# Lengths of element 0 by themselves, expert weights ahead of the roots, and an earlier division, in an audio tower on eight cores

## The chip, the cores and the metric

The kernel runs on all 8 cores of one Trainium2 chip (two dies of four cores). The batch of 32 is divided: each core computes 4 batch elements and no data passes between cores. The time of a run is the device time of the slowest core, in microseconds (us). Engines are called TensorE (PE), VectorE (DVE), ScalarE (ACT), GpSimd (POOL) and SyncE (SP, which issues DMAs).

## The reference

x is (32, 375, 64). For each element of the batch:

- Token selection: scores are x times a vector; the 187 best of 375 tokens are gathered in order of score, each multiplied by the sigmoid of its score.
- Attention with 8 heads of 8 channels over the layer-normed tokens. Queries and keys are each divided by their length, `q / max(|q|, 1e-12)`, logits are scaled by a factor per head, a bias from a small network over the log distance is added, softmax, values, projection, and the tokens are added back.
- A mixture of 8 experts: layer norms, a router that takes the 2 best experts, a gelu network of width 128 for every expert, the weighted sum, added to the tokens.

The output is (32, 187, 64) in f32.

## The kernel before

The program is written out by hand: each engine has a list of calls in a fixed order, and semaphores tie the lists together. An engine runs its list strictly in order, so a call that waits holds everything behind it. The tokens of an element lie in two tiles of 94 and 93 rows.

One element b goes through these steps, by the names of the helpers:

- VectorE ranks the tokens (`rank_column(b, c)`, L748, three columns c) and writes one-hot columns (`place_column(b, c)`, L755). TensorE gathers with them (`gather(b)`, L1220), ScalarE copies the result into `hsel` (`gathered_tokens(b)`, L426).
- VectorE takes mean and variance (`moments(b)`, L762, L765), and for a pair of elements the root and the normed tokens (`ln_step`, `normalise`, L803 to L812; ScalarE's part is `ln_roots`, L433, L435). TensorE transposes them (L1231) and multiplies with the weights (`queries_keys_values(b)`, L1243).
- ScalarE squares queries and keys (`squares(b)`, L464) and copies them (`queries_keys_values(b)`, L469). VectorE sums the squares by head (`len_step(g, 0)`, L821), scales (`len_step(g, 1)`, L828), ScalarE takes a logarithm and an exponential (`len_roots(g)`, L442, L444), and VectorE makes three Newton steps (`len_step(g, 2..4)`, L772 to L776). g is a pair of elements: (0, 1) and (2, 3). `scale_heads(b)` (L839) multiplies.
- The result is split in f16 parts: `high_parts` and `repeated_parts` on ScalarE (L480, L487), `low_parts` on VectorE for element 0 (L849) and on GpSimd for the others (L352). TensorE transposes them (`transpose_heads(b)`, L1262), and ScalarE and VectorE copy the keys and queries out (L493, L501, L862).
- Attention runs in eight pieces an element: `row_max(b, n)` on TensorE (L1282, L1284) makes logits for the maximum, `split_max(b, n)` on VectorE (L869) takes it; `queries_less_max(b, g)` (TensorE L1292, ScalarE L506) hands the maxima back after four pieces, `logits(b, u)` (L1308, L1312), `exps(b, u)` (ScalarE L513) and `weigh(b, u)` (L1328) do the rest. `row_max` of piece n waits until the maximum of piece n - 2 has been read, since two PSUM banks are used in turn.
- `outputs_back(b)` (L1337) transposes the sums, VectorE divides (`divide(b)`, L877, L879), `normed_outputs(b)` (L1344) and `project(b)` (L1351) follow, and `add_attention(b)` (L886).
- Experts in three chunks, chunk 0 being elements 0 and 1: `norm_tokens` (L916, L920), `norm_parts` (L929, L931), `transpose_normed` (L1361), `route` (L1368), `first` (L1377), `gelu`, `second` (L1400), and weighting on VectorE and GpSimd.
- `high_weights()` on ScalarE (L566, L567) makes the f16 high half of the first expert weights; VectorE makes the low half (`low_weights`, L1004).

`keep_awake(n)` (L1411) issues n matmuls of 128 columns that nobody reads, to fill TensorE's list where it would wait.

Of the kernel before, what the change touches and what calls it, by code (L numbers as in the profile page):

```python
# [14 lines left out]
B = B_ALL // CORES  # L15
# [7 lines left out]
TP, TC = 125, 3  # L23
# [7 lines left out]
WSCALE = 64.0  # L31
QW = 32
GROUPS = ((0, 2), (2, 2))
ORDER = (0, 1, 4, 5, 2, 3, 6, 7)
CHUNKS = ((0, 2), (2, 1), (3, 1))
SMALL = C + 4 + H + 1
# [5 lines left out]
NEWTON = 3  # L42
# [9 lines left out]
def group_of(b):  # L52

    return [b0 <= b < b0 + count for b0, count in GROUPS].index(True)

# [33 lines left out]
def audio_tower(nc, x, small, weights, row_params, experts, w1_twice, w2_rows, b2_twice, rel_log, out):  # L89
# [7 lines left out]
    with ctx:  # L97
# [283 lines left out]
        def _(act):  # L381
# [54 lines left out]

            def len_roots(g):

                b0, count = GROUPS[g]
                b = slice(b0, b0 + count)  # L440
                act.wait_ge(len_steps, (2 + NEWTON) * g + 2)
                nc.scalar.activation(qk_factor[:, b, :], len_v[:, b, :], ACT.Ln).then_inc(len_log, 1)  # L442
                act.wait_ge(len_log, g + 1)
                nc.scalar.activation(qk_factor[:, b, :], qk_factor[:, b, :], ACT.Exp, scale=-0.5).then_inc(len_root, 1)  # L444
# [16 lines left out]
            def squares(b):  # L461
                act.wait_ge(qkv_ready, b + 1)
                pv = qkv_at[b][0:HALF, 0:6 * C].rearrange("p (t f) -> p t f", t=2)
                nc.scalar.activation(sq[:, b, :, :], pv[:, :, 0:2 * C], ACT.Square).then_inc(sq_done, 1)  # L464
# [121 lines left out]
            gate_exps(2, 2)  # L586
            normed_tokens(0)
            squares(0)
            squares(1)
            queries_keys_values(0)  # L590
            queries_keys_values(1)
            len_roots(0)
            gathered_tokens(2)
            high_parts(0)
            repeated_parts(0)
            queries_turned(0)
            keys_turned(0)
            gathered_tokens(3)
            high_parts(1)
            repeated_parts(1)  # L600
            ln_roots(1)
            high_weights()

            queries_less_max(0, 0)
            queries_turned(1)
# [10 lines left out]
            squares(3)  # L616
            queries_keys_values(2)
            exps(0, 6)
            len_roots(1)
            queries_less_max(1, 0)  # L620
            queries_keys_values(3)
            exps(0, 7)
# [68 lines left out]
        def _(dve):  # L691
# [122 lines left out]

            def len_step(g, n):

                at, (b0, count) = (2 + NEWTON) * g, GROUPS[g]
                b = slice(b0, b0 + count)
                if n == 0:
                    dve.wait_ge(sq_done, b0 + count)  # L820
                    nc.vector.tensor_reduce(len_v[:, b, :].rearrange("p b (g o) -> p (b g) o", o=1),  # L821
                                            sq[:, b, :, :].rearrange("p b t (g d) -> p (b t g) d", d=D),
                                            AX.X, ALU.add).then_inc(len_steps, 1)
                elif n == 1:
                    dve.wait_ge(len_steps, at + 1)
                    dve.wait_ge(inv_scale, 1)
                    lv = len_v[:, b, :].rearrange("p b (t f) -> p (b t) f", t=2)
                    nc.vector.scalar_tensor_tensor(lv, lv, 1e-24, qk_inv[:, :, :].rearrange("p (o q) h -> p o (q h)", o=1)  # L828
                                                   .broadcast_to([HALF, 2 * count, 2 * H]),
                                                   ALU.max, ALU.mult).then_inc(len_steps, 1)  # L830
                else:
                    if n == 2:
                        dve.wait_ge(len_root, g + 1)
                    newton(len_v[:, b, :], qk_factor[:, b, :], len_t[:, b, :], len_steps, at + 2, n - 2)

            def scale_heads(b):
                dve.wait_ge(len_steps, (2 + NEWTON) * (group_of(b) + 1))
                dve.wait_ge(qkv_out, b + 1)
                nc.vector.tensor_tensor(qn[:, b, :, :].rearrange("p t (g d) -> p t g d", d=D),  # L839
                                        qkv[:, b, :, 0:2 * C].rearrange("p t (g d) -> p t g d", d=D),  # L840
# [214 lines left out]
            rank_column(2, 1)  # L1055
            rank_column(2, 2)
            gates_open(2, 2)
            rank_column(3, 0)
            for c in range(TC):
                place_column(2, c)  # L1060
            len_step(0, 0)
            len_step(0, 1)
            rank_column(3, 1)
            for n in range(2, 2 + NEWTON):
                len_step(0, n)
            scale_heads(0)
            rank_column(3, 2)
            low_parts(0)
            place_column(3, 0)
            for hh in range(2):  # L1070
                transposed_keys(0, hh)
            place_column(3, 1)
            place_column(3, 2)
            scale_heads(1)
            split_max(0, 0)
            moments(2)
            split_max(0, 1)
# [16 lines left out]
            low_weights(0)  # L1094
            split_max(1, 2)
            low_weights(1)
            len_step(1, 0)
            len_step(1, 1)
            split_max(1, 3)
            for n in range(2, 2 + NEWTON):  # L1100
                len_step(1, n)
            split_max(1, 4)
            scale_heads(2)
            split_max(1, 5)
# [33 lines left out]
            for i in range(1, 1 + NEWTON):  # L1138
                norm_step(0, i)
            norm_tokens(0)  # L1140
            norm_parts(0)
            divide(B - 2)

            dve.wait_ge(xsT_ready, 1)
            n = tiles(0)
# [48 lines left out]
        def _(pe):  # L1194
# [249 lines left out]
            keep_awake(8)  # L1444
            queries_keys_values(0)
            queries_keys_values(1)
            keep_awake(4)
            gather(2)
            keep_awake(44)
            transpose_heads(0)  # L1450
            keep_awake(12)

            pe.wait_ge(const_pool, 10)
            pe.wait_ge(q_loaded, 16)
            row_max(0, 0)
            gather(3)
            row_max(0, 1)
            keep_awake(4)
            row_max(0, 2)
            keep_awake(6)  # L1460
            row_max(0, 3)
# [201 lines left out]
```

## Time and profile before

| | |
|---|---|
| median of 3 runs | 102.89 us (102.62 to 105.83) |
| the profiled execution's own time | 102.84 us |
| span of its slowest core (core 5) | 101.1 us |
| spans of the 8 cores | 100.0 to 101.1 us |
| granted TensorE clock, by core | 0.987 to 0.994 |
| TensorE busy | 90.4 us (89% of the span) |
| VectorE busy | 76.9 us (76%) |
| ScalarE busy | 59.0 us (58%) |
| GpSimd busy | 21.0 us (21%) |

The busy shares are means over the whole span. Weight loads overlap matmuls and are counted apart. The profiled execution took 1.7 us more than the span of its slowest core, which is what lies before the first and after the last recorded instruction.

### The profile page before, as it was taken

Reading aid. Unit: us, or ns where it says so; the run is one execution under the profiler, and the core shown is the slowest. Engines: PE = TensorE matmul, PEld = TensorE weight load, DVE = VectorE, ACT = ScalarE, POOL = GpSimd, SP = SyncE. Lnnn points to the kernel's source line nnn. Section 1 sums busy time; section 2 is a strip of 40 time slices with the busy share of each in tenths; the row PEclk is TensorE's granted clock in tenths of the full one; section 3 lists DMA queues with packets and bytes.
Section 4 is the critical chain, followed back from the end, with each engine's and each line's share of the span. In section 5 each row is a group of like instructions: output and inputs, shape, how many; then the busy total and the mean of one; then the engine's idle time right before and its main releaser. Section 6 shows DMA issues by size and latency. Waiting matters only on the chain.

```text
span 101.1 us, 2531 instructions; the slowest of 8 cores (100.0 to 101.1 us)
## 1 busy us (share of the span) xinstructions
PE 90.4 (89%) x903; PEld 68.7 (68%) x903; DVE 76.9 (76%) x266; ACT 59.0 (58%) x157; POOL 21.0 (21%) x57
## 2 busy tenths in 40 slices
PE   0999999897995999999799999997988999999950
PEld 0685598697883687657585588645846988797840
DVE  5849987999899837784657656877696699997581
ACT  3983433174537866766986656355599556547030
POOL 6570030010040000031040000000000045688800
PEclk9999999999999999999999999999999999999997
DMA  1620274993000000000000000000000000000000
GB/s 47 101 70 0 49 138 123 219 223 89 11 3 0 0 0 6 0 0 3 0 0 6 0 0 0 6 0 0 0 0 6 3 0 10 9 12 18 12 16 12
DMA packets 4514, 3.02 MB, mean 30 GB/s; under 512 B 1251, under 2 KB 4243, under 8 KB 4501
## 3 DMA queue, kind: packets, MB, share of 16 engines
q1 hardware_dynamic: 4351, 2.81, 12.8%
q8 instruction: 7, 0.11, 0.5%
q10 hardware_dynamic: 150, 0.04, 0.2%
q14 instruction: 6, 0.05, 0.2%
HBM read 2.65 MB, written 0.21 MB: 28 GB/s over the span
## 4 chain that ended last, share of the span: by engine, by line
PE 63%; DVE 21%; ACT 7%; issue 5%; POOL 1%; DVEq 0%; POOLq 0%; ACTq 0%
PE s L1308 8%; PE s L1411 7%; PE s L1400 6%; PE s L1282 5%; PE s L1284 4%; PE s L1312 4%; PE MB L1328 4%; PE s L1428 2%; PE s L1377 2%; PE s L1243 2%; DVE stack L869 2%; PE s L1203 2%; DVE yw L986 2%; DVE n_z L916 2%; PE MB L1400 1%
## 5 line engine op out<-in xcount | busy, mean ns | idle before, releaser
L869 DVE TENSOR_REDUCE stack<-s 94x2 f16<-94x374 f32 x32 | 16.9, 545 | 8.8 <-PE s L1284 8.5
L513 ACT ACTIVATE P<-s 94x376 f32<-94x376 f32 (+1 forms) x32 | 15.2, 479 | 12.0 <-PE s L1312 9.9
L1308 PE MATMUL s<-bias_k,flip 96*94 96x376 f16 (+1 forms) x64 | 15.7, 325 | 1.2 <-ACT qT L506 1.2
L373 POOL TENSOR_TENSOR yw<-yw 94x256 f32<-94x256 f32 (+2 forms) x18 | 9.1, 505 | 32.6 <-DVE yw L986 31.5
L1411 PE MATMUL s<-ident 128*128 128x128 f16 (+1 forms) x168 | 13.3, 237 | 2.3 <-POOL ident L319 2.3
L1411 PEld LDWEIGHTS s<-ident 128*128 128x128 f16 (+1 forms) x168 | 11.8, 110 | 3.3 <-POOL ident L319 2.3
L560 ACT ACTIVATE hT<-s,experts_p 128x188 f32<-128x188 f32 x32 | 11.2, 421 | 3.5 <-PE s L1377 3.4
L1282 PE MATMUL s<-bias_q,flip 96*94 96x374 f16 x32 | 10.6, 332 | 0.9 <-ACT kT L501 0.6
L1312 PE MATMUL s<-qT,kT 128*94 128x188 f16 (+1 forms) x64 | 10.4, 243 | 0.0
L1284 PE MATMUL s<-kT,qT 128*94 128x374 f16 x32 | 10.3, 323 | 0.0
L1400 PE MATMUL s<-w,hT 128*94 128x64 f32 x96 | 10.0, 249 | 0.0
L1400 PEld LDWEIGHTS s<-w,hT 128*94 128x94 f32 x96 | 8.8, 162 | 1.4 <-issue 1.1
L1312 PEld LDWEIGHTS s<-qT,kT 128*94 128x94 f16 (+1 forms) x64 | 7.8, 122 | 2.4
L1308 PEld LDWEIGHTS s<-bias_k,flip 96*94 96x94 f16 (+1 forms) x64 | 6.7, 124 | 3.6 <-ACT qT L506 1.3
L1377 PE MATMUL s<-xsT,w1s 128*128 128x188 f16 x64 | 7.8, 245 | 0.3 <-ACT hT L560 0.3
L1328 PE MATMUL MB<-P,V 93*32 93x188 f32 (+1 forms) x128 | 8.0, 333 | 0.0
L352 POOL TENSOR_TENSOR stack<-qn,stack 94x128 f16<-94x128 f32 x6 | 2.4, 423 | 26.6 <-ACT stack L480 26.6
L1282 PEld LDWEIGHTS s<-bias_q,flip 96*94 96x94 f16 x32 | 3.9, 121 | 3.1 <-ACT kT L501 1.0
L1377 PEld LDWEIGHTS s<-xsT,w1s 128*128 128x128 f16 x64 | 5.1, 101 | 1.4 <-ACT hT L560 0.7
L748 DVE SCALAR_TENSOR_TENSOR flags<-s,sc,before 125x375 f16<-125x375 f32 x9 | 5.2, 604 | 0.5 <-PE s L1203 0.5
L986 DVE TENSOR_TENSOR yw<-s,wfull 94x512 f32<-94x512 f32 (+1 forms) x6 | 3.8, 638 | 1.4 <-PE s L1400 1.4
L1328 PEld LDWEIGHTS MB<-P,V 93*32 93x32 f32 (+1 forms) x128 | 2.7, 108 | 2.6 <-issue 1.0
(189 smaller groups left out, 170.5 us busy)
## 6 DMA issues: line engine op xcount, KB each, us to landing
bias_k<-bias_scratch SPq DMA_DIRECT2D x2, 423.0 KB, 5.2
w1raw<-w_twice_dram SPq DMA_DIRECT2D x1, 512.0 KB
bias_q<-bias_scratch SPq DMA_DIRECT2D x1, 421.5 KB, 4.2
X<-in_x_dram SPq DMA_DIRECT2D x4, 90.0 KB, 3.4
w<-w_rows_dram SPq DMA_DIRECT2D x1, 256.0 KB, 8.3
out_dram<-yo SPq DMA_DIRECT2D x4, 23.5 KB
out_dram<-yo SPq DMA_DIRECT2D x4, 23.2 KB
w_all<-weights_dram SPq DMA_DIRECT2D x1, 65.0 KB
```

The source lines that it names most:

```text
L373: nc.gpsimd.tensor_tensor(yw[:, m, 0:half, :], yw[:, m, 0:half, :], yw[:, m, half:2 * half, :], ALU.add).then_inc(y_sum, 1)
L513: nc.scalar.activation(P[0:rows, pair, 2 * k:2 * k + 2, :].rearrange("p j l -> p (j l)"), s2[0:rows, 512 * k:512 * k + 2 * LQ], ACT.Exp, s ...
L560: nc.scalar.activation(hT[:, e, 2 * b:2 * b + 2, :].rearrange("p t l -> p (t l)"), layer1[n % 4][:, 0:LQ], ACT.Gelu, bias=b1c[:, e:e + 1], ...
L869: nc.vector.tensor_reduce(stack[:, b, half, 0, 2 * j:2 * j + 2, 24:25], s1[0:HALF, 512 * (n % 2):512 * (n % 2) + 2 * NSEL].rearrange("p (h ...
L1282: mm(o.rearrange("p (h m) -> p h m", h=2), flip16[:, :], bias_q[:, 2 * j:2 * j + 2, shear:shear + NSEL], start=True, stop=False)
L1284: mm(o.rearrange("p (h m) -> p h m", h=2), qT1[:, b, g, half * HALF:(half + 1) * HALF], kT[:, b, g, hh:hh + 2, 0:NSEL], start=False, stop= ...
L1308: mm(s2[0:rows, at:at + 2 * LQ].rearrange("p (h l) -> p h l", h=2), flip16[:, 0:rows], bias_k[:, part, h0:h0 + 2, shear:shear + LQ], start ...
L1312: last = mm(s2[0:rows, at + j * LQ:at + (j + 1) * LQ], kT[:, b, g, 2 * k + j, tile * HALF:tile * HALF + rows], qT2[:, g, :], start=False, ...
L1328: last = mm(MB[QW * hh:QW * hh + QW, g * LQ:(g + 1) * LQ], V[0:rows, b, tile, 4 * g + hh, :], P[0:rows, u, hh, :], start=tile == 0, stop=t ...
L1377: last = mm(layer1[n % 4][:, 0:LQ], w1s[:, e, part, :], xsT[:, 2 * b:2 * b + 2, :].rearrange("p t l -> p (t l)"), start=part == 0, stop=pa ...
L1400: last = mm(o[:, (e - at) * C:(e - at + 1) * C], hT[:, e, m, :], w2[:, e, :], start=False, stop=True, skip_group_check=True)
L1411: mm(bank[:, 0:128], operand[:, :], operand[:, :], start=True, stop=True)
```

## The change

Three things are moved and one is divided. The lengths of elements 0 and 1 are no longer summed and rooted as a pair: a new table `LENGTHS` has element 0, element 1, and the pair (2, 3), so `len_step` and `len_roots` are called for three groups. ScalarE copies queries, keys and values of element 0 right behind its squares. On VectorE all three `rank_column(3, c)` and `place_column(3, c)` stand elsewhere than before, and `high_weights` on ScalarE stands ahead of `ln_roots(1)`. `divide(2)` stands ahead of `norm_parts(0)`. On TensorE `gather(3)` stands behind `row_max(0, 1)`, and the fillers around it are 22 and 10 where there were 4, 44 and 4.

```diff
+LENGTHS = ((0, 1), (1, 1), (2, 2))
...
             def len_roots(g):
-                b0, count = GROUPS[g]
+                b0, count = LENGTHS[g]
...
             squares(0)
+            queries_keys_values(0)
             squares(1)
-            queries_keys_values(0)
+            len_roots(0)
             queries_keys_values(1)
-            len_roots(0)
             gathered_tokens(2)
             high_parts(0)
             repeated_parts(0)
+            len_roots(1)
             queries_turned(0)
             keys_turned(0)
             gathered_tokens(3)
             high_parts(1)
             repeated_parts(1)
+            high_weights()
             ln_roots(1)
-            high_weights()
...
             def len_step(g, n):
-                at, (b0, count) = (2 + NEWTON) * g, GROUPS[g]
+                at, (b0, count) = (2 + NEWTON) * g, LENGTHS[g]
...
             def scale_heads(b):
-                dve.wait_ge(len_steps, (2 + NEWTON) * (group_of(b) + 1))
+                dve.wait_ge(len_steps, (2 + NEWTON) * (min(b, 2) + 1))
...
             norm_tokens(0)
+            divide(B - 2)
             norm_parts(0)
-            divide(B - 2)
...
             queries_keys_values(1)
-            keep_awake(4)
             gather(2)
-            keep_awake(44)
+            keep_awake(22)
             transpose_heads(0)
             keep_awake(12)
...
             row_max(0, 0)
+            keep_awake(10)
+            row_max(0, 1)
             gather(3)
-            row_max(0, 1)
-            keep_awake(4)
             row_max(0, 2)
```

VectorE's list from the gates of elements 2 and 3 to the first maximum of element 0, before. `flags,rank<-MB` is `rank_column(3, c)`, the `onehot` rows are place columns, `len_v`, `len_t` and `qk_factor` the lengths, `qn` is `scale_heads`, `kT` the turned keys and `stack<-s` a `split_max`.

```order
L748 SCALAR_TENSOR_TENSOR flags,rank<-MB,sc,before 125x375
L755 TENSOR_SCALAR onehot<-place,rank,gate 125x188 x3
L821 TENSOR_REDUCE len_v<-sq 94x64
L828 SCALAR_TENSOR_TENSOR len_v<-len_v,qk_inv 94x64
L748 SCALAR_TENSOR_TENSOR flags,rank<-MB,sc,before 125x375
...
L839 TENSOR_TENSOR qn<-qkv,qk_factor 94x256
L748 SCALAR_TENSOR_TENSOR flags,rank<-MB,sc,before 125x375
L849 TENSOR_TENSOR stack<-qn,stack 94x2x8x8 x2
L755 TENSOR_SCALAR onehot<-place,rank,gate 125x188
L862 COPY kT<-MA 32x2x188 x2
L755 TENSOR_SCALAR onehot<-place,rank,gate 125x188 x2
L839 TENSOR_TENSOR qn<-qkv,qk_factor 94x256
```

Here the ranking and the place columns of element 3 lie scattered between the steps of the lengths, ahead of the first maximum.

The same stretch of VectorE's list in the changed kernel, up to the first maximum.

```order
L757 TENSOR_SCALAR onehot<-place,rank,gate 125x188 x3
L823 TENSOR_REDUCE len_v<-sq 94x32
L830 SCALAR_TENSOR_TENSOR len_v<-len_v,qk_inv 94x32
L750 SCALAR_TENSOR_TENSOR flags,rank<-MB,sc,before 125x375
...
L841 TENSOR_TENSOR qn<-qkv,qk_factor 94x256
L823 TENSOR_REDUCE len_v<-sq 94x32
L830 SCALAR_TENSOR_TENSOR len_v<-len_v,qk_inv 94x32
L851 TENSOR_TENSOR stack<-qn,stack 94x2x8x8 x2
L750 SCALAR_TENSOR_TENSOR flags,rank<-MB,sc,before 125x375
L864 COPY kT<-MA 32x2x188 x2
L774 SCALAR_TENSOR_TENSOR len_t<-qk_factor 94x32
L776 TENSOR_TENSOR len_t<-len_t,len_v 94x32
L778 SCALAR_TENSOR_TENSOR qk_factor<-len_t,qk_factor 94x32
L841 TENSOR_TENSOR qn<-qkv,qk_factor 94x256
L750 SCALAR_TENSOR_TENSOR flags,rank<-MB,sc,before 125x375
L757 TENSOR_SCALAR onehot<-place,rank,gate 125x188 x3
```

The five length steps are there twice with half as many elements, 10 instructions where there were 5, and the last ranking and all three place columns of element 3 stand behind `scale_heads(1)`, directly ahead of the first maximum; everything ahead of that maximum before is still ahead of it.

ScalarE's list around `high_weights`, before (L566 and L567), from the copy of the gathered tokens of element 3 to the first handing back of maxima (L506).

```order
L426 ACTIVATE hsel<-MB 94x128
L480 ACTIVATE stack<-qn 94x32x8
L487 ACTIVATE stack<-qn 94x2x8x8 x2
L433 ACTIVATE ln_y<-mv,eps 94x4
L435 ACTIVATE ln_y<-ln_y 94x4
L566 ACTIVATE w1s<-w1raw 128x8x128
L567 ACTIVATE wrs<-experts_p 128x8
L506 ACTIVATE qT<-s 128x188
```

Here the two weight instructions lie between the roots and the handing back.

The same stretch of ScalarE's list in the changed kernel.

```order
L427 ACTIVATE hsel<-MB 94x128
L481 ACTIVATE stack<-qn 94x32x8
L488 ACTIVATE stack<-qn 94x2x8x8 x2
L567 ACTIVATE w1s<-w1raw 128x8x128
L568 ACTIVATE wrs<-experts_p 128x8
L434 ACTIVATE ln_y<-mv,eps 94x4
L436 ACTIVATE ln_y<-ln_y 94x4
L507 ACTIVATE qT<-s 128x188
```

The two weight instructions moved from behind the roots to ahead of them; the rest of the stretch keeps its order.

## Rows read from the trace of the kernel before

**Rows 1.** Chain of waits, 33 to 36 us: start, us, engine, what, line.

```profile
33.05 0.46 DVE stack L869
...
34.17 1.01 DVE stack L869 x2
35.23 0.26 PE s L1292 x2
```

**Rows 2.** Timeline of VectorE; in brackets idle time ahead and its releaser.

```profile
20.31 0.95 DVE L755 TENSOR_SCALAR onehot<-place,rank,gate 125x188 f32<-125x188 f32 x3
21.47 0.68 DVE L821 TENSOR_REDUCE len_v<-sq 94x64 f32<-94x512 f32 x1 [0.21 <-ACT sq L464]
...
23.79 0.42 DVE L839 TENSOR_TENSOR qn<-qkv,qk_factor 94x256 f32<-94x256 f32 x1
...
25.78 0.72 DVE L862 COPY kT<-MA 32x376 f16<-32x376 f16 x2 [0.31 <-PE MA L1262]
...
27.56 0.55 DVE L869 TENSOR_REDUCE stack<-s 94x2 f16<-94x374 f32 x1
...
29.75 0.55 DVE L869 TENSOR_REDUCE stack<-s 94x2 f16<-94x374 f32 x1 [0.16 <-PE s L1284]
...
31.01 0.54 DVE L869 TENSOR_REDUCE stack<-s 94x2 f16<-94x374 f32 x1
```

**Rows 3.** VectorE groups by shape, 14 to 45 us: busy, mean ns.

```profile
L821 DVE TENSOR_REDUCE len_v<-sq 94x64 f32<-94x512 f32 x2 | 1.4, 682 | 0.6 <-ACT sq L464 0.6
...
L730 DVE TENSOR_REDUCE sc<-prod 125x3 f32<-125x192 f32 x2 | 0.6, 327 | 0.0
...
L828 DVE SCALAR_TENSOR_TENSOR len_v<-len_v,qk_inv 94x64 f32<-94x64 f32 x2 | 0.4, 222 | 0.1
...
L774 DVE TENSOR_TENSOR ln_t<-ln_t,ln_v 94x4 f32<-94x4 f32 x2 | 0.3, 158 | 0.1
```

**Rows 4.** Timeline of TensorE, 22 to 31 us.

```profile
25.23 0.34 PE L1262 MATMUL s<-ident,stack 94*128 94x94 f16 x4 [0.53 <-DVE stack L849]
...
26.98 1.15 PE L1220 MATMUL MB<-X,onehot 125*94 125x64 f32 x12
...
29.88 0.33 PE L1262 MATMUL s<-ident,stack 94*128 94x94 f16 x4
...
30.36 0.26 PE L1292 MATMUL s<-ident,stack 94*128 94x94 f16 x2
30.45 0.33 PE L1282 MATMUL s<-bias_q,flip 96*94 96x374 f16 x1
```

**Rows 5.** Timeline of ScalarE and GpSimd, 28 to 33 us.

```profile
28.16 0.27 ACT L426 ACTIVATE hsel<-MB 94x128 f32<-94x128 f32 x1 [0.90 <-PE MB L1220]
...
28.82 0.81 POOL L352 TENSOR_TENSOR stack<-qn,stack 94x128 f16<-94x128 f32 x2 [6.54 <-ACT stack L480]
...
31.37 1.04 ACT L566 ACTIVATE w1s<-w1raw 128x1024 f16<-128x1024 f32 x1
...
32.41 0.30 ACT L506 ACTIVATE qT<-s 128x188 f16<-128x188 f16 x1
```

**Rows 6.** Timeline around the division of element 2.

```profile
68.58 0.64 PE L1337 MATMUL MB<-ident,oT 128*94 128x128 f32 x4
...
69.40 0.42 DVE L931 TENSOR_TENSOR xs<-n_x,xs 94x256 f16<-94x256 f32 x1
69.75 0.25 DVE L877 RECIPROCAL rz<-MB 94x16 f32<-94x16 f32 x1
...
70.62 0.33 PE L1361 MATMUL MA<-ident,xs 94*128 94x94 f16 x4
```

**Rows 7.** Fillers on the chain of waits, cold and warm.

```profile
5.14 1.60 PE s L1411 x14
...
12.60 1.56 PE s L1411 x28
```

**Rows 8.** Busy times by stretch, with granted TensorE clock (PEclk).

```profile
30.00:32.50 2.50, 1.60 (x21) 1.13 (x18) 2.34 (x12) 1.54 (x5) 0.00 (x0) 1.00 0.00 0
```

More of the change, by code:

```diff
@@ L618, in _ @@
             exps(0, 6)
-            len_roots(1)
+            len_roots(2)
             queries_less_max(1, 0)
@@ L1057, in _ @@
             gates_open(2, 2)
-            rank_column(3, 0)
             for c in range(TC):
@@ L1062, in _ @@
             len_step(0, 1)
-            rank_column(3, 1)
+            rank_column(3, 0)
             for n in range(2, 2 + NEWTON):
@@ L1066, in _ @@
             scale_heads(0)
-            rank_column(3, 2)
+            len_step(1, 0)
+            len_step(1, 1)
             low_parts(0)
-            place_column(3, 0)
+            rank_column(3, 1)
             for hh in range(2):
                 transposed_keys(0, hh)
-            place_column(3, 1)
-            place_column(3, 2)
+            for n in range(2, 2 + NEWTON):
+                len_step(1, n)
             scale_heads(1)
+            rank_column(3, 2)
+            for c in range(TC):
+                place_column(3, c)
             split_max(0, 0)
@@ L1096, in _ @@
             low_weights(1)
-            len_step(1, 0)
-            len_step(1, 1)
+            len_step(2, 0)
+            len_step(2, 1)
             split_max(1, 3)
             for n in range(2, 2 + NEWTON):
-                len_step(1, n)
+                len_step(2, n)
             split_max(1, 4)
```

## The prediction, made before the changed kernel was timed

> **What bounds the kernel now.** I read the busy shares first: TensorE 89%, but VectorE 76%, and the change lies in one stretch. So I read the chain of waits there, then VectorE's timeline, then those of TensorE, ScalarE and GpSimd beside it. In the chain the reader is to see that from 33.05 to 35.17 us it is VectorE that works, and that at 35.23 TensorE starts to hand back maxima only as VectorE has taken the eighth maximum of element 0 [rows 1]. From there on the chain runs mostly over TensorE to the end, so what happens ahead of 35.2 us counts by one number alone: when that eighth maximum is done.
>
> VectorE's timeline tells what sets it. From the first maximum (27.56) to 35.17 it has one gap, 0.16 us at 29.75, and ahead of it two, 0.21 us for the squares of element 1 at 21.47 and 0.31 us for the turned keys at 25.78 [rows 2]. So in this stretch VectorE is full; a chain of waits shows the lengths on it (21.47 to 23.79), but each wait for a root is filled with rankings and place columns that have to be done anyway.
>
> **The lengths of element 0, sooner.** Place columns of element 2 now start where the first ranking of element 3 stood. Three of them took 0.95 us at 20.31 [rows 2]; from 19.9 they are done by 20.86, just as the squares of element 0 are (20.8). The sum over 256 elements instead of 512 lies between the 327 ns of a sum over 192 and the 682 ns of one over 512 [rows 3]: along the line between them 0.40 us. The steps over 32 elements lie between 158 ns (4 elements) and 222 ns (64) [rows 3]: 0.19 us. The lengths of element 0 go 20.82 to 21.45, the logarithm and exponential to 21.98 (a little less than the 0.55 us that they take now), three Newton steps to 22.65. So `scale_heads(0)` starts at 22.65 instead of 23.79 [rows 2], 1.1 us sooner; TensorE's transposes of element 0 start at 24.1 instead of 25.23 [rows 4], the turned keys at 24.65 instead of 25.78.
>
> **What VectorE pays.** All that VectorE did ahead of the first maximum still stands ahead of it: three rankings, three place columns of element 3, both `scale_heads`. Before, the five length steps cost 0.68 + 4 x 0.22 = 1.56 us. Now twice (0.40 + 4 x 0.19) = 2.32 us, so 0.76 more, and each of the five extra instructions waits for the one ahead of it by a semaphore, about 0.03 us (the ends and starts of such pairs in the timeline): 0.15. That is 0.9 us more work. Against it go the gaps: 0.21, 0.31 and some 0.08 ahead of the first Newton step, 0.60 in all. New ones of about 0.05 come in at the keys. Step by step: keys from 24.65 to 25.37, Newton steps of element 1 from 25.4, `scale_heads(1)` at 26.06, the last ranking at 26.40, place columns from 27.03, first maximum at 27.9. Before it was 27.56 [rows 2]. **The first maximum comes 0.35 us later**, though its logits are ready 1.1 us sooner. The bounds are -1.1 us, if nothing but the chain of the lengths held it, and +0.9 us, if no gap is filled. I take +0.35, since the timeline shows a full VectorE.
>
> The Trainium skill, "VectorE: DVE Perf Modes", section on the TRN2 errata, has a table by which a VectorE instruction costs 58 cycles and one per element at 0.96 GHz, and says beside it that the fixed part measures some 150 cycles. By the table's 58 an instruction over 4 elements would take 65 ns and the split would cost VectorE 0.4 us less, so the first maximum would come no later than now; by 150 it is 160 ns. The trace has 158 ns [rows 3] and decides for the latter.
>
> **The gather of element 3.** Its last place column now ends at 27.99 (27.19 before), so `gather(3)`, which ran 26.98 to 28.13 [rows 4], ends about 28.85: the third column starts at 28.02 and eight of the twelve passes are still to come. It is moved behind `row_max(0, 1)`, so pieces 0 and 1 no longer wait for it, but `row_max(0, 2)` does, at 28.7; the maxima of pieces 1 to 3 are held by VectorE and the two banks anyway and shift by the same 0.35. Behind the gather hangs a second line: ScalarE's copy at 28.16, high parts, GpSimd's low parts at 28.82 for 0.81 us [rows 5], transposes of element 1 on TensorE, and behind those in TensorE's list `queries_less_max(0, 0)` at 30.36 and `row_max(0, 4)` at 30.45 [rows 4]. From the gather's end to the end of the low parts it took 1.5 us, so now to 30.35. The transposes start at 30.4 instead of 29.88, the handing back 0.48 us later, `row_max(0, 4)` at 30.95, and its maximum, 0.56 us behind, at 31.5. It was 31.01 [rows 2]. **That is 0.15 us more** than VectorE's own shift. Bounds: 0, if the gather ends sooner than by this sum, and 0.3.
>
> **High weights.** The cast takes 1.04 us, and `qT` of the first handing back starts only at 32.41 behind it, though TensorE had it ready at 30.6 [rows 4, 5]. It now stands at 31.37 [rows 5] behind roots that wait for the moments of element 3, which VectorE takes behind the maximum of 29.75 [rows 2]; in the new place it lies in that wait. Parts of element 1 are now done by 29.85, the weights by 30.9, and the roots are asked for at 31.3, so they don't wait for the weights. No transfer runs any more (the DMA share, the column behind the clock, is 0.00 [rows 8]). `qT` starts at 31.75, 0.65 us sooner, and so do the first logits and exponentials. Worth on the path: nothing, since TensorE then stands again before the eighth maximum [rows 1]. If that cover is gone, it is worth up to 0.65.
>
> **The division.** TensorE's sums of element 2 are out at 69.22, the division starts at 69.75 behind the low part of the experts' input, and transposes of that input at 70.62 [rows 6]. Now: division at 69.25, cast 69.80, low part 70.12 to 70.54, transposes at 70.57. The attention side gets its tokens 0.5 us sooner, but TensorE's list has the experts' transposes and `logits(3, 5)` ahead of the projection. **Worth 0.05 us**, between -0.3 (experts held by the division and nothing won) and +0.5.
>
> **Fillers.** 60 stood between the projection of element 1 and the first `row_max`, now 34, at 56 ns each [rows 7]. They end at about 23.3, and TensorE idles 0.8 us until 24.1, and again some 0.5 us before the place columns of element 3. No cost, as long as the clock holds: it was granted in full at 30.00 to 32.50, where TensorE was busy 1.60 of 2.50 us [rows 8].
>
> **The sum.** 0.35 + 0.15 - 0.05 = +0.45 on the profiled execution's 102.84 us gives **103.3 us**. The profiled execution stands 0.05 us below the median of 102.89, so no correction is due.
>
> **Rivals.**
>
> 1. *The sooner lengths go through.* If VectorE has air that I count as work (starts overlap ends by 0.05 to 0.1 us in many pairs), the first maximum follows its logits: -1.0, and with the division 101.8. For it: the chain of waits does lead over the lengths and keys. Against: a gap of only 0.16 between 27.56 and 35.17. Half of that is likelier than all of it.
> 2. *Only the exponentials count.* Sooner handing back of maxima (0.65 us) reaches the end, the split costs nothing: 102.84 - 0.65 = 102.2. Against: the start at 35.23 is released by VectorE [rows 1].
> 3. *The clock falls.* With 26 fillers fewer and idle times of 0.8 and 0.5 us close together TensorE could come to its lower level, 1.2 GHz. What that costs is in the trace: 14 fillers in 1.60 us early on, 114 ns each, against 28 in 1.56 later, 56 ns [rows 7]. It decides if the drop comes before gather(3): eight passes 0.66 more, four `row_max` 0.32 each, transposes and handing back 0.48, together 2.4 on top of 0.45: 105.7, slower. Against: rows 8.
> 4. *Nothing moves*: the split's cost and the filled gaps cancel, 102.8.
>
> **How the numbers follow.** Forecast 103.3, chance 0.50, its own range 102.9 to 103.9. Rival 1 in part or whole 0.20, rival 2 0.08, rival 4 0.14, rival 3 0.06, other 0.02. The range for 8 in 10 runs from 101.8 (rival 1) to 103.9. Over 2% (2.06 us, about what a measurement tells from no change) is faster than 100.8, which no case reaches (0.03 for the unforeseen), and slower than 104.9, rival 3 (0.06). Within: 0.91.
>
> **What would show it.** `scale_heads(0)` about 1.1 us sooner; VectorE without gaps from there to the first maximum, and that maximum no sooner; sums over 32 lengths at 0.40 and Newton steps at 0.19 us; ScalarE's weights cast inside its former wait, with `qT` some 0.65 us sooner; the eighth maximum done 0.5 us later. Times are to be taken from a point that the change leaves alone, such as the first pass of `queries_keys_values(0)`. I am wrong if the first maximum comes sooner than now, if the eighth does although the first doesn't, or if fillers behind 23 us take 0.1 us each.

## The result, and the profile after

The changed kernel took 103.27 us (median of 6 runs, 103.11 to 103.50), the kernel before 102.87 us (6 runs). The ratio is 1.0046, with a 95% interval of 1.0028 to 1.0063: 0.4 to 0.5 us slower, within 2%. The forecast was 103.3 us.

The page of the changed kernel has the same shares of busy time as before; VectorE has 0.7 us more (77.6 against 76.9), and the granted clock is a 9 (90% or more of full speed) in every slice but the last.

```profile
span 101.5 us, 2500 instructions; the slowest of 8 cores (100.8 to 101.5 us)
...
PE 90.0 (89%) x883; PEld 67.6 (67%) x883; DVE 77.6 (76%) x271; ACT 59.4 (58%) x159; POOL 20.8 (21%) x57
...
PEclk9999999999999999999999999999999999999996
```

VectorE's timeline of the changed kernel, as [rows 2] for the kernel before (start, us, engine, line, what; in brackets idle time ahead, where it is 0.15 us or more):

```profile
19.62 0.19 DVE L741 RECIPROCAL gate<-egate 125x6 f32<-125x6 f32 x1
19.92 0.95 DVE L757 TENSOR_SCALAR onehot<-place,rank,gate 125x188 f32<-125x188 f32 x3
20.79 0.41 DVE L823 TENSOR_REDUCE len_v<-sq 94x32 f32<-94x256 f32 x1
...
22.65 0.42 DVE L841 TENSOR_TENSOR qn<-qkv,qk_factor 94x256 f32<-94x256 f32 x1
...
24.65 0.72 DVE L864 COPY kT<-MA 32x376 f16<-32x376 f16 x2
...
26.06 0.42 DVE L841 TENSOR_TENSOR qn<-qkv,qk_factor 94x256 f32<-94x256 f32 x1
26.52 0.61 DVE L750 SCALAR_TENSOR_TENSOR flags<-MB,sc,before 125x375 f16<-125x375 f32 x1
...
27.05 0.95 DVE L757 TENSOR_SCALAR onehot<-place,rank,gate 125x188 f32<-125x188 f32 x3
27.92 0.54 DVE L871 TENSOR_REDUCE stack<-s 94x2 f16<-94x374 f32 x1
...
30.10 0.55 DVE L871 TENSOR_REDUCE stack<-s 94x2 f16<-94x374 f32 x1 [0.16 <-PE s L1289]
...
31.44 0.55 DVE L871 TENSOR_REDUCE stack<-s 94x2 f16<-94x374 f32 x1
```

The reader is to see three things. The sum of lengths starts at 20.79 and `scale_heads(0)` at 22.65, as forecast on this axis. From there to the first maximum at 27.92 no row has a bracket: VectorE nowhere stands for 0.15 us. And the place columns end directly ahead of that maximum. Its groups by shape, which answer to [rows 3]:

```profile
L823 DVE TENSOR_REDUCE len_v<-sq 94x32 f32<-94x256 f32 x2 | 0.8, 408 | 0.0
...
L776 DVE TENSOR_TENSOR len_t<-len_t,len_v 94x32 f32<-94x32 f32 x2 | 0.4, 186 | 0.1
```

The new shapes cost 408 and 186 ns, against 400 and 190 in the forecast.

TensorE's timeline, as [rows 4]:

```profile
19.41 1.54 PE L1248 MATMUL s<-w_all,xnT 65*94 65x192 f32 x8
...
24.10 0.34 PE L1267 MATMUL s<-ident,stack 94*128 94x94 f16 x4 [0.95 <-DVE stack L851]
...
27.57 1.36 PE L1225 MATMUL MB<-X,onehot 125*94 125x64 f32 x12 [0.68 <-DVE onehot L757]
...
30.49 0.34 PE L1267 MATMUL s<-ident,stack 94*128 94x94 f16 x4
...
30.83 0.25 PE L1297 MATMUL s<-ident,stack 94*128 94x94 f16 x2
...
35.63 0.26 PE L1297 MATMUL s<-ident,stack 94*128 94x94 f16 x2 [0.66 <-DVE stack L871]
```

The transposes of element 0 start at 24.10 (25.23 before), the gather of element 3 runs 27.57 to 28.93 (26.98 to 28.13), and the maxima are handed back a second time at 35.63 (35.23). ScalarE and GpSimd, as [rows 5]:

```profile
28.97 0.27 ACT L427 ACTIVATE hsel<-MB 94x128 f32<-94x128 f32 x1 [2.83 <-PE MB L1225]
...
29.84 1.04 ACT L567 ACTIVATE w1s<-w1raw 128x1024 f16<-128x1024 f32 x1
...
31.72 0.31 ACT L507 ACTIVATE qT<-s 128x188 f16<-128x188 f16 x1
...
29.62 0.81 POOL L353 TENSOR_TENSOR stack<-qn,stack 94x128 f16<-94x128 f32 x2 [8.06 <-ACT stack L481]
```

The weights are cast at 29.84 in ScalarE's former wait, and `qT` leaves at 31.72 instead of 32.41.

**One point to count from.** The first pass of `queries_keys_values(0)` starts at 18.3 to 19.7 us, differently on each core and in each execution. In the kernel before, the chain of waits of cores 4 (18.39) and 5 (19.48) lies on TensorE's own matmuls from 2.3 to 16.4 us, and what differs is how long these go at about half pace. These are the same six fillers, first on core 4, then on core 5, neither with a wait ahead:

```profile
8.76 0.51 PE L1411 MATMUL MA<-ident 128*128 128x128 f16 x6
8.75 0.82 PE L1411 MATMUL MA<-ident 128*128 128x128 f16 x6
```

The clock column shows 1.00 there on both cores, so this difference is read from the durations and not from that column. The gather of element 0 behind them starts at 10.30 and 11.39 us, and these 1.09 us are the whole difference of the two cores at the point. On one core of `lengths_alone` and one of `work_ahead` the slow pace lasted so long that the point lies at 22.5 us, and executions with such a late core are left out of the ratios. Behind the point the cores agree within 0.1 us at the end and within 0.03 at the first maximum and the handing back, except in `fewer_fillers` and at the end of `places_on_gpsimd`, where the clock fell. It is at 19.41 in the rows above and at 19.48 on the core that [rows 2] show. The table counts from it and has the median of the cores, read from every core's timeline. The handing back follows the end of the eighth maximum by 0.06 us, so the text also calls its column the eighth maximum.

| kernel | first maximum starts | second handing back (eighth maximum) starts | last instruction ends | ratio of times, 95% interval |
|---|---|---|---|---|
| before | +8.08 | +15.75 | +81.62 | 1 |
| changed | +8.51 | +16.22 | +82.12 | 1.0046 (1.0028 to 1.0063) |
| lengths_alone | +8.51 | +16.22 | +82.12 | 1.0037 (1.0017 to 1.0057) |
| weights_alone | +8.08 | +15.75 | +81.64 | 1.0007 (0.9994 to 1.0021) |
| divide_alone | +8.08 | +15.75 | +81.66 | 1.0002 (0.9988 to 1.0016) |
| work_ahead | +8.85 | +16.51 | +82.38 | 1.0074 (1.0051 to 1.0097) |
| work_behind | +8.51 | +16.23 | +82.11 | 1.0052 (1.0033 to 1.0070) |
| places_on_gpsimd | +7.84 | +16.66 | +82.54, two cores +84.2 | 1.0121 (1.0091 to 1.0151) |
| fewer_fillers | +8.57 (8.51 to 8.81) | +17.95 (17.63 to 18.78) | +84.3 (83.5 to 85.3) | 1.0327 (1.0280 to 1.0374) |
| keys_late | +8.08 | +15.26 | +81.15 | 0.9958 (0.9945 to 0.9972) |
| keys_old_weights | +8.08 | +15.75 | +81.64 | 1.0000 (0.9981 to 1.0019) |
| keys_late_changed | +8.51 | +15.74 | +81.62 | 1.0007 (0.9996 to 1.0018) |
| maxima_first | +8.08 | +14.71 | +81.62 | 0.9992 (0.9981 to 1.0003) |

By this count the change costs 0.43 us at the first maximum, 0.47 at the eighth and 0.50 at the end. The busy times between the point and the first maximum, before and changed (length, then busy time of PE, PEld, DVE, ACT and POOL with instructions, granted clock, DMA share, GB/s), say of what the 0.43 is made:

```profile
19.48:27.56 8.08, 7.32 (x98) 6.89 (x98) 7.20 (x28) 4.44 (x13) 0.40 (x2) 1.00 0.50 118
19.41:27.92 8.51, 6.64 (x80) 5.89 (x80) 7.89 (x33) 4.63 (x15) 0.41 (x2) 1.00 0.38 109
```

VectorE works 7.89 instead of 7.20 us, 0.69 more with five more instructions, and idles 0.62 instead of 0.88, 0.26 less.

### The profile page after: what moved, and what is told of

Its sections match the earlier page's. It is cut to its first block, busy times and chain, and to the rows that moved or that the text cites. A ratio compares the mean times of both kernels' runs of the same rounds, so it can differ in the third digit from the quotient of the medians.

```text
span 101.5 us, 2500 instructions; the slowest of 8 cores (100.8 to 101.5 us)
## 1 busy us (share of the span) xinstructions
PE 90.0 (89%) x883; PEld 67.6 (67%) x883; DVE 77.6 (76%) x271; ACT 59.4 (58%) x159; POOL 20.8 (21%) x57
## 4 chain that ended last, share of the span: by engine, by line
PE 60%; DVE 24%; ACT 6%; issue 5%; POOL 1%; DVEq 0%; POOLq 0%; ACTq 0%
PE s L1313 9%; PE s L1405 6%; PE s L1416 5%; PE s L1287 5%; PE MB L1333 4%; PE s L1317 4%; PE s L1289 4%; PE s L1433 2%; PE s L1382 2%; DVE stack L871 2%; DVE xn L814 2%; DVE flags L750 2%; DVE yw L988 2%; PE MB L1342 1%; PE s L1208 1%
## 5 line engine op out<-in xcount | busy, mean ns | idle before, releaser
L374 POOL TENSOR_TENSOR yw<-yw 94x256 f32<-94x256 f32 (+2 forms) x18 | 9.1, 504 | 32.6 <-DVE yw L988 31.5
L1416 PE MATMUL s<-ident 128*128 128x128 f16 (+1 forms) x148 | 12.0, 239 | 2.3 <-POOL ident L320 2.3
L1416 PEld LDWEIGHTS s<-ident 128*128 128x128 f16 (+1 forms) x148 | 10.6, 111 | 3.3 <-POOL ident L320 2.3
L757 DVE TENSOR_SCALAR onehot<-place,rank,gate 125x188 f32<-125x188 f32 x12 | 4.6, 423 | 0.1
```

The source lines that it names most:

```text
L374: nc.gpsimd.tensor_tensor(yw[:, m, 0:half, :], yw[:, m, 0:half, :], yw[:, m, half:2 * half, :], ALU.add).then_inc(y_sum, 1)
L1416: mm(bank[:, 0:128], operand[:, :], operand[:, :], start=True, stop=True)
```

## The experiments

**Which part of the change costs.** Three kernels each make one part of the change. `lengths_alone` is the changed kernel with two pieces turned back:

```diff
-            divide(B - 2)
             norm_parts(0)
+            divide(B - 2)
...
-            high_weights()
             ln_roots(1)
+            high_weights()
```

> The kernel before with the lengths split, the list orders and the fillers around them, but with the weights and the division where they were. Theory (a full VectorE up to the eighth maximum of element 0): the whole loss comes from this part, so +0.4 us against the kernel before, ratio 1.004, and the eighth maximum 0.45 us later, counted from the first pass of queries, keys and values of element 0. Rival (the parts lose or win apart from each other): near 0 here, and the 0.4 us in one of the other two parts.

Measured: 1.0037, and +16.22 and +82.12 in the table, as in the changed kernel. `weights_alone` and `divide_alone` are the kernel before with one of these pieces turned the new way:

```diff
+            high_weights()
             ln_roots(1)
-            high_weights()
```

> The kernel before with the high weights ahead of the second token roots, nothing else. Theory: the copy of the first maxima handed back starts 0.7 us sooner and the eighth maximum stays where it is, so 0.0 us, ratio 1.000. Rival (the sooner exponentials reach the end): -0.65 us, ratio 0.994.

```diff
+            divide(B - 2)
             norm_parts(0)
-            divide(B - 2)
```

> The kernel before with the division of element 2 ahead of the parts of the experts' input, nothing else. By the changed kernel's trace the transposes of that input start 0.02 us later than the rest of the shift: 0.0 us, ratio 1.000. The recorded forecast had -0.05. Rival (the 0.4 us come from here): +0.4, ratio 1.004.

Measured: 1.0007 and 1.0002, both intervals with 1 in them, and the eighth maximum at +15.75 in both. So the whole loss comes with the lengths and what was reordered around them. No run divides the lengths and leaves the order; that the extra work makes the loss is read from VectorE's busy times above. ScalarE's row of `weights_alone`, where the point to count from is at 19.57, shows `qT` at +11.89; before it was 32.41 - 19.48 = +12.93.

```profile
31.46 0.30 ACT L506 ACTIVATE qT<-s 128x188 f16<-128x188 f16 x1
```

A copy that leaves a full microsecond sooner (0.7 had been expected, but here the roots are not late by the 0.35 us of the changed kernel), and nothing at the end.

**Whether VectorE's work sets the eighth maximum.** Two idle instructions were added to the changed kernel, writing to a tile that nobody reads, once ahead of the first maximum and once behind the eighth.

```diff
+            for k in range(2):
+                nc.vector.tensor_scalar(idle[:, k, :], place[:, :], 1.0, 1.0, ALU.mult, ALU.mult)
             split_max(0, 0)
```

> The changed kernel with two more VectorE instructions over 188 elements (0.29 us each by their pace) ahead of the first maximum, writing to a tile that nobody reads. Theory (a full VectorE): the first and the eighth maximum 0.58 us later than in the changed kernel, and the end too: 103.85, ratio to the kernel before 1.0095. Rival (VectorE has air ahead of the first maximum, and the logits or the gather set it): less than half of it, ratio below 1.007.

> The changed kernel with the same two VectorE instructions right behind the eighth maximum, where VectorE stands for 1.8 us. Theory: nothing, 103.3, ratio 1.004. Rival (VectorE's load counts wherever it lies): ratio 1.0095, as with the two ahead.

VectorE's timeline of `work_ahead`, on core 1:

```profile
27.43 0.42 DVE L1082 TENSOR_SCALAR idle<-place 125x188 f32<-125x188 f32 x2
27.77 0.54 DVE L872 TENSOR_REDUCE stack<-s 94x2 f16<-94x374 f32 x1
```

The two took 0.34 us from their start to that of the maximum, not 0.58: with constants as operands one costs 0.17 us of VectorE's time, where a place column costs 0.29. So the expected size, taken from the wrong row, was missed, and the end moved by less than half of 0.58, as the rival had it. Against the 0.34 that they really took, the first maximum moved by 0.34, the eighth by 0.29 and the end by 0.26 (table). The ratio's interval, 1.0051 to 1.0097, has room for both theories; the starts in the trace decide: what was added came through to the first maximum in full, and all eight cores agree on it within 0.02 us. Behind the eighth maximum the same two cost nothing (+82.11, against +82.12).

**Taking work off VectorE ahead of the first maximum.** In the changed kernel GpSimd makes the place columns of element 3:

```diff
             values(0)
+            for c in range(TC):
+                pool.wait_ge(rank_done, TC * (B - 1) + c + 1)
+                if c == 0:
+                    pool.wait_ge(gate_done, 6)
+                nc.gpsimd.tensor_scalar(onehot[:, B - 1, c, :], place[:, :], rank[:, B - 1, c:c + 1],
+                                        gate[:, B - 1, c:c + 1], ALU.is_equal, ALU.mult).then_inc(onehot_done, 1)
...
             rank_column(3, 2)
-            for c in range(TC):
-                place_column(3, c)
             split_max(0, 0)
```

> The changed kernel with the three place columns of element 3 made by GpSimd, which idles from 21.6 to 29.6 us. Theory: VectorE is full up to the eighth maximum, three columns took it 0.87 us, so the first and the eighth maximum come 0.8 us sooner than in the changed kernel: 102.4 to 102.5, ratio to the kernel before 0.996. If the first maximum then waits for its keys or the gather, less. Rival (the chain of the lengths, keys and logits sets it): as the changed kernel, 103.3, ratio 1.004. A third: GpSimd and VectorE slow each other, and less than half of the 0.8 us shows.

A miss: 1.0121. Timeline of the slowest core (6), where the point to count from is at 18.41:

```profile
21.07 1.02 POOL L370 TENSOR_SCALAR onehot<-place,rank,gate 125x188 f32<-125x188 f32 x1 [0.51 <-DVE flags L756]
21.21 0.39 DVE L782 TENSOR_TENSOR len_t<-len_t,len_v 94x32 f32<-94x32 f32 x1
...
26.25 0.55 DVE L877 TENSOR_REDUCE stack<-s 94x2 f16<-94x374 f32 x1
...
26.44 0.99 POOL L370 TENSOR_SCALAR onehot<-place,rank,gate 125x188 f32<-125x188 f32 x1 [1.57 <-DVE flags L756]
...
27.48 0.88 PE L1229 MATMUL MB<-X,onehot 125*94 125x64 f32 x8 [0.55 <-POOL onehot L370]
...
36.70 0.52 PE L1293 MATMUL s<-kT,qT 128*94 128x374 f16 x1
```

Its busy times from 35 to 50 us (length, then busy time of PE, PEld, DVE, ACT and POOL, granted clock, DMA share, GB/s):

```profile
35.00:50.00 15.00, 14.66 (x116) 10.11 (x116) 8.68 (x23) 8.81 (x25) 1.16 (x4) 0.89 0.01 2
```

The first maximum did come sooner, +7.84 against +8.51. But GpSimd takes 1.0 us for a column, where VectorE makes three in 0.95, so the third column, which waits for the last ranking, ended at +9.0 instead of VectorE's +8.6. The gather, ScalarE's copy, the parts of element 1 and their transposes hang on it, and the eighth maximum came at +16.66, 0.44 later than in the changed kernel. This shows the forecast's second line, over the gather, as a bound of its own, only just behind VectorE's. It also means that this run can't say what less work on VectorE alone would bring. One multiplication on VectorE beside the first column took 0.39 instead of 0.19 us; the rest up to the first maximum went at its old pace. On cores 3 and 6 the clock fell on top of it: 0.89 on the mean from 35 to 50 us, matmuls of the maxima 0.52 instead of 0.32 us, and 1.65 us more at the end than on the other six. TensorE had waited for the gather's columns, for the low parts and for maxima before that. In two of the four executions behind the ratio no core was below 0.985 on the mean, and they took 103.69 and 103.90 us; the two with cores at 0.975 took 104.33 and 104.37. So the later gather costs 0.4 to 0.6 us against the changed kernel, and the fallen clock the rest.

**The fillers.** The forecast put fillers at nothing as long as the clock holds, and had the fall of the clock as rival 3. In the changed kernel 44 were taken away:

```diff
             gather(2)
-            keep_awake(22)
             transpose_heads(0)
-            keep_awake(12)
...
             row_max(0, 0)
-            keep_awake(10)
             row_max(0, 1)
```

> The changed kernel without the 22, the 12 and the 10 fillers between the projection of element 1 and the second piece of logits. Theory of the record: fillers lie in waits, so nothing as long as the clock holds, ratio 1.004. Rival 3 of the record: with some 2.5 us less work on TensorE its clock falls to the lower level in or behind this stretch; matmuls of a maximum then take 0.5 instead of 0.32 us, and the kernel takes 1 to 2.4 us more, ratio 1.014 to 1.03.

The ratio is 1.0327 (3.4 us), more than the upper end. TensorE's timeline on the slowest core (0):

```profile
24.04 0.34 PE L1267 MATMUL s<-ident,stack 94*128 94x94 f16 x4 [2.18 <-DVE stack L851]
...
27.51 2.15 PE L1225 MATMUL MB<-X,onehot 125*94 125x64 f32 x12 [0.53 <-DVE onehot L757]
29.45 0.52 PE L1287 MATMUL s<-bias_q,flip 96*94 96x374 f16 x1
```

Its busy times in three stretches, columns as above:

```profile
25.00:27.50 2.50, 1.52 (x4) 0.49 (x5) 2.33 (x9) 1.01 (x3) 0.00 (x0) 0.50 0.07 25
27.50:30.00 2.50, 2.49 (x14) 2.30 (x15) 1.91 (x8) 0.31 (x2) 0.00 (x0) 0.50 0.00 0
35.00:40.00 5.00, 3.99 (x22) 2.76 (x22) 2.49 (x7) 2.95 (x7) 0.00 (x0) 0.82 0.00 0
```

TensorE now waits 2.2 us for its transposes at 24.04, and from 25.0 to 30.0 (and on to 31) the granted clock is 0.50, its lower level of 1.2 GHz. The gather takes 2.15 us instead of 1.36, `row_max` 0.52 a matmul. On every one of the eight cores the mean clock is 0.940 to 0.967, where it was 0.987 or more in the changed kernel. So 44 fillers of 56 ns each keep 3% of the kernel's time (106.47 against 103.27 us), and the change's own cut, from 76 to 56 fillers between the projections and the transposes of element 1, stayed on the safe side. The price that the forecast gave for rival 3, 2.4 us, was for one stretch up to the handing back. By the second handing back the median core is 1.7 us later than in the changed kernel, at the end 2.2, and the slowest core, where the clock fell a second time (0.82 on the mean from 35 to 40 us), 3.2.

**Where the 0.5 us can be had.** If the eighth maximum alone counts, what stands ahead of it and is not needed by it should be put behind it. VectorE's two key copies of element 1 are such work. `keys_late` is the kernel before with:

```diff
+            high_weights()
             ln_roots(1)
-            high_weights()
...
             split_max(0, 5)
-            transposed_keys(1, 0)
-            transposed_keys(1, 1)
             split_max(0, 6)
             split_max(0, 7)
+            transposed_keys(1, 0)
+            transposed_keys(1, 1)
```

> The kernel before (lengths in pairs, old division) with the high weights ahead of the roots and VectorE's two key copies of element 1 behind the eighth maximum instead of ahead of the seventh. Theory: the eighth maximum alone counts. The copies take 0.71 us; the eighth maximum can come no sooner than its logits, 0.56 us behind the sixth maximum, so it moves by 0.5 us, and since the copies end before the next element's logits are asked for, the end moves too: 102.4, ratio 0.995. Rival (the copies are then late for element 1's logits): 0, ratio 1.000.

Measured: 102.48 us, ratio 0.9958 (0.9945 to 0.9972), as expected: less than 2%, but clear of 1, and below both kernels. Its timeline, with the point to count from at 19.53:

```profile
33.02 1.00 DVE L869 TENSOR_REDUCE stack<-s 94x2 f16<-94x374 f32 x2
...
34.18 0.55 DVE L869 TENSOR_REDUCE stack<-s 94x2 f16<-94x374 f32 x1 [0.16 <-PE s L1284]
...
34.64 0.71 DVE L862 COPY kT<-MA 32x376 f16<-32x376 f16 x2
...
34.78 0.26 PE L1292 MATMUL s<-ident,stack 94*128 94x94 f16 x2 [0.16 <-DVE stack L869]
```

The eighth maximum starts at 34.18 behind a bracket of 0.16: it now waits for its logits. The copies follow, and the handing back leaves at 34.78.

The same with the weights in their old place:

> The kernel before with VectorE's two key copies of element 1 behind the eighth maximum, but the high weights where they were. Theory: the first handed back maxima then leave ScalarE 0.95 us later than with the weights ahead, so the logits of the seventh and eighth piece come later, 33.8 and 34.6 us on the time axis of the trace before; the eighth maximum starts at 34.6 at best, ends 0.1 us sooner than before at most: ratio 0.999. Rival (the weights' place is worth nothing here too): as with the weights ahead, ratio 0.996.

Measured: 1.0000, the eighth maximum at +15.75, as before to the hundredth. ScalarE's `qT` on core 5, counted from 19.07:

```profile
32.01 0.30 ACT L506 ACTIVATE qT<-s 128x188 f16<-128x188 f16 x1
```

It leaves at +12.94, and the seventh and eighth maximum wait for logits that stand in TensorE's list behind the pieces this copy feeds. So neither of the two moves is worth anything alone, and together they are worth 0.5 us: each of the two waits was hidden by the other. In the changed kernel, where the weights are ahead already:

> The changed kernel with VectorE's two key copies of element 1 behind the eighth maximum, nothing else. Theory: here the weights are already ahead, so the same 0.5 us as in the kernel before come off the eighth maximum and the end: 102.8, ratio to the kernel before 1.000. Rival (the gain was of another kind): ratio 1.004.

Measured: 1.0007, all of the change's loss won back, eighth maximum at +15.74 against +16.22.

The last experiment goes further and puts the Newton steps and the normed tokens of elements 2 and 3 behind the maxima too. VectorE's part of it (TensorE transposes the tokens behind `logits(0, 4)`, and ScalarE's copies and squares are put in the matching order):

```diff
             split_max(0, 4)
-            for n in range(1, 1 + NEWTON):
-                ln_step(1, n)
-            normalise(1)
             split_max(0, 5)
-            transposed_keys(1, 0)
-            transposed_keys(1, 1)
             split_max(0, 6)
             split_max(0, 7)
+            transposed_keys(1, 0)
+            transposed_keys(1, 1)
+            for n in range(1, 1 + NEWTON):
+                ln_step(1, n)
             split_max(1, 0)
+            normalise(1)
             split_max(1, 1)
```

> The kernel before with the high weights ahead, and on VectorE all eight maxima of element 0 ahead of the key copies of element 1, of the Newton steps and of the normed tokens of elements 2 and 3; TensorE's and ScalarE's lists are put in the matching order (the tokens are transposed behind two pieces of element 1). Theory: the eighth maximum is then set by its logits only, about 33.6 instead of 35.2 us, and up to 1 us more than with the late keys comes off the end if what is put off (2.2 us of VectorE's work, and with it the lengths of element 2) still comes in time: 101.4 to 102.4, ratio 0.986 to 0.995. Rival: what is put off becomes the bound, and the time is 102.9 or more, ratio 1.000 or above.

The rival holds, at its edge: 0.9992. The eighth maximum came 1.04 us sooner than before (+14.71), and the end did not move (+81.62). Its chain of waits (core 0, the point to count from at 19.28) says where that went:

```profile
33.38 0.56 DVE stack L869
...
35.33 0.55 DVE stack L869
35.88 0.45 DVE xn L812 x2
...
36.35 0.80 PE MB L1231 x4
```

Behind the eighth maximum (33.38) the chain now leads over element 1's first maximum, the normed tokens at 35.88 and their transposes at 36.35: what was put off has become what is waited for.

## Why the prediction was right or wrong, point by point

- **What bounds the kernel.** Held. The eighth maximum carried its shift to the end: 0.47 there, 0.50 at the end for the changed kernel; 0.29 and 0.26 with work ahead of it; 0.49 and 0.47 sooner with the late keys; nothing with work behind it. It holds only while the work put off behind it isn't what is waited for (`maxima_first`: the eighth maximum 1.04 us sooner, the end where it was), which the forecast had not said.
- **The lengths of element 0.** Held, but for 0.07 us. 22.65 was forecast and read, yet the changed kernel's axis lies 0.07 us earlier (19.41 against 19.48), so counted from the common point `scale_heads(0)` starts at +3.24 and not at +3.17; transposes (24.10) and keys (24.65) are late by the same. Place columns of element 2 started at 19.92, +0.51, and not at 19.9 on the axis before, +0.42: VectorE stood 0.11 us ahead of them, from the end of the gates at 19.81. Their later start puts the sum of lengths at +1.38 instead of +1.34, and the roots add 0.03.
- **What VectorE pays.** Right in kind, 0.08 us too small: 0.43 us instead of 0.35. The durations were right to 10 ns (408 and 186). The 0.07 us are those of the lengths of element 0, and `scale_heads(1)` has them too. Two misses behind it cancel but for 0.02. The last ranking came 0.46 us behind the start of `scale_heads(1)` (26.06 to 26.52), where the forecast had 0.34, and the place columns followed the ranking by 0.53 (27.05) instead of 0.63. In total the work grew by 0.69 us and the idle time fell by 0.26, where the forecast had 0.9, with the waits between steps, against 0.55.
- **The gather of element 3.** The line exists (`places_on_gpsimd`), but its term of 0.15 us was too large. The fifth maximum came where it was forecast, at 31.44 on the earlier axis (31.51, forecast 31.5), yet of its 0.50 us VectorE's own shift made 0.43 and this line 0.07, and by the eighth maximum it was 0.04. I had moved the whole 0.48 us between transposes and handing back of [rows 4], but part of that was a wait for the fourth maximum; it is 0.34 now. The forecast's 0.50 for both terms against 0.47 measured is partly luck: the first term was 0.08 too small, the second 0.10 too large.
- **High weights.** Held, also alone: sooner on ScalarE (`weights_alone`), nothing at the end. Rival 2, by which the sooner exponentials reach the end, falls with `weights_alone`. That they were worth nothing was said with the condition that the eighth maximum stays VectorE's; `keys_late` against `keys_old_weights` shows the condition, at 0.5 us. The forecast's bound of 0.65 for it was not passed.
- **The division.** The 0.05 us did not come. At the end the cores differ by more than what it does (`lengths_alone` without it and the changed kernel with it both end at +82.12), and the rows next to it say 0.02 us later: the transposes of the experts' input start 2.06 us behind the sums, 2.04 before. Timeline of the changed kernel there, as [rows 6]:

```profile
68.98 0.64 PE L1342 MATMUL MB<-ident,oT 128*94 128x128 f32 x4
...
69.66 0.25 DVE L879 RECIPROCAL rz<-MB 94x16 f32<-94x16 f32 x1 [0.21 <-PE MB L1342]
...
70.47 0.42 DVE L933 TENSOR_TENSOR xs<-n_x,xs 94x256 f16<-94x256 f32 x1
...
71.04 0.33 PE L1366 MATMUL MA<-ident,xs 94*128 94x94 f16 x4 [0.33 <-DVE xs L933]
```

  The division starts 0.68 us behind the start of TensorE's sums (68.98) instead of 1.17 [rows 6], as forecast, and the low part ends at 70.89. But the transposes start 0.15 us behind that, where I had put 0.03 between VectorE's end and TensorE's start. The timeline before could have told: there the transposes of the divided sums start at 70.46, 0.14 us behind the end of the division at 70.32.
- **Fillers.** No cost, as said. The clock row of the page stays at 9 up to the last slice, with TensorE's waits at 0.95 and 0.68 us instead of 0.8 and 0.5. Rival 3 counts 26 fillers fewer; ten new ones stand behind the first `row_max` and four fewer behind the second, so it was 20. Rival 3 did not come, but its mechanism is real: without 44 of the 56 fillers left it came on all eight cores, and with all 56, but longer waits, on two of eight (`places_on_gpsimd`).
- **The sum.** +0.45 was forecast; the traces have +0.50, and the medians +0.40. The 0.1 between the two is inside the interval of the ratio (0.29 to 0.65 us), and in the two profiled executions 0.07 of it lies ahead of the point to count from.
- **The rule for a VectorE instruction.** The Trainium skill, "VectorE: DVE Perf Modes", section on the TRN2 errata, has 58 cycles and one per element in a table, and some 150 as what it measures. The trace agrees with the 150: (150 + 32) / 0.96 GHz is 190 ns, and 186 were read. By the table's 58 the five extra instructions would cost 0.48 us less than by 150, not 0.4 as the forecast says; its conclusion is the same. The ten steps cost 0.73 us more than the five did (408 + 4 x 186 ns twice, against 682 + 4 x 222), though they cover as many elements: it is the part of an instruction that doesn't shrink with its size that makes the split lose. This is worked out from rows; no run has the split without the new order.

## What to carry to other kernels

A chain of waits that leads over a step is no proof that the step should be made sooner: if the engine that waits for it fills the wait with work that has to be done anyway, dividing the step only adds fixed costs to an engine that was full. Find the one hand-over through which a stretch reaches the rest (here the eighth maximum), count all the work ahead of it on its engine, and put behind it what it doesn't need; then look at the second wait that had been hidden, since two moves that are worth nothing apart can be worth 0.5 us together. And matmuls that nobody reads are not free to cut because they lie in waits.

## What the runs showed of the hardware that was not expected

- The cut of 44 fillers of 56 ns (2.5 us of TensorE's work, all between 21.7 and 26.6 us of the changed kernel) brought the granted clock to 0.50 from 25 to 31 us on the slowest core, a mean of 0.940 to 0.967 on all eight, and the kernel 3% more time. In `places_on_gpsimd` the clock fell on two of eight cores that ran the same program with the same waits, and stayed up on six.
- A TENSOR_SCALAR on VectorE over 125 x 188 f32 elements costs 0.17 us of the engine's time with two constants as operands, and 0.29 with two operands read per partition. The first operation differs too (a multiplication, a comparison), and no run parts the two.
- GpSimd takes 1.0 us for a place column, of which VectorE makes three in 0.95.
- At 8.8 us of the kernel before the same six fillers took 0.51 us on one core and 0.82 on another, with the clock column at 1.00 on both. Between 8.8 and 11.4 us these two cores come apart by 1.09 us, and keep that distance.
